# Attention: the softmax's shift worked out in PSUM with scalar operands, and the loop over four images written out

## The chip, the cores and the metric

The kernel runs on one NeuronCore of a Trainium2 chip, as one program. The metric is the time of an execution on the device in microseconds. A core has five engines that run side by side and meet at semaphores: TensorE (PE), VectorE (DVE), ScalarE (ACT), GpSimd (POOL) and SyncE (SP, which here issues DMAs). They work on SBUF; TensorE writes its results to PSUM, in eight banks, from where VectorE and ScalarE read them.

## The reference

One block of a network on eight images of 16 x 16 tokens with 256 channels, in float32. First attention within each row and within each column of an image, then a mixture of experts, two of eight for each token:

```python
    q = jnp.einsum('bhwd,ed->bhwe', x, Wq) + bq      # k and v likewise
    r_qk = jnp.einsum('bhwd,bhkd->bhwk', q, k) - gw[0] * _dist(w, x.dtype)
    r_attn = jax.nn.softmax(r_qk, axis=-1)
    r_out = jnp.einsum('bhwk,bhkd->bhwd', r_attn, v)
    c_qk = jnp.einsum('bhwd,bgwd->bwhg', q, k) - gw[0] * _dist(h, x.dtype)
    c_attn = jax.nn.softmax(c_qk, axis=-1)
    c_out = jnp.einsum('bwhg,bgwd->bhwd', c_attn, v)
    return jnp.einsum('bhwd,ed->bhwe', r_out + c_out, Wo) + bo
...
    x = x + _L0_conv_ref(_ln_c(x), ...)
    t = _to_tokens(x)
    t = t + _L0_ffn_ref(_ln_t(t), gate_w, w1, w2, w3)
```

A softmax of scores s subtracts each row's maximum before the exponential. Here that shift is kept in the form cq - (s_max + cq), where cq is the part of the scores that a query adds to all its keys: the kernel's scores leave cq out, and adding and subtracting it rounds the shift as the reference's own maximum is rounded.

## The kernel before

The program has three stages: the attention over the eight images, the routing of the 2048 tokens to the experts, and the experts' tiles of 128 tokens. Every engine has its own instruction list, written by hand; nothing is scheduled by a planner. Engines meet at counting semaphores, and on VectorE and GpSimd an operation that reads what the one before it wrote waits on a semaphore of its own engine too (`Chain.link`, semaphores `chain_dve` and `chain_pool`).

The attention is a pipeline over images. `phase1` (L328) calls each engine's `step(i, par, lags)` for i = 0 to 10; a step works on image i (NOW: normalise, transpose, the query and value products), image i - 1 (LAST: the scores S in PSUM bank 4, the softmax), image i - 2 (OLD: probabilities times values, residual, moments of the second normalisation) and image i - 3 (OLDEST: second normalisation, gate matmuls, stores). An image has 256 tokens, two blocks of 128 (M2 = 2). Steps 0 to 3 and 8 to 10 are written out; steps 4 to 7 are a loop `Fori(2, B // 2)` of two passes with two steps each, in which the counts to wait for are worked out in registers.

What a step does around the change, by engine and line of the profile:

- TensorE: transposes of the probabilities (`bank<-ident,prob`) and of the normalised image (`bank<-ident,xn`), S (`bank<-..,qT_..`), probabilities times values, the query product (`m_hi`), the value product (`vo_hi`), then the gate matmuls (`bank<-gateT,xn2T`), which wait for ScalarE's copy xn2T.
- VectorE: pT_lo and xnT_lo (L809, L777), then the scores with their bias and maximum (L829 for columns, L832 for rows; s_max has two columns for each of the two blocks), s_top (L839), s_neg (L840), the residual x_sb (L847), the moments st and mv (L739, L742), the inverse sums p_inv (L859), the probabilities prob (L861, L865), qT_lo (L872), cq and v_lo (L877, L878).
- ScalarE: the exponentials with s_neg as bias (L639, L641), whose sums p_inv waits for; then xn2T.
- GpSimd: ve and rstd (L503, L504) from VectorE's moments, then 512-column passes over SBUF: the second normalisation xn2 (L513, L515), the first normalisation of the next image xn (L474, L476), and x_sb plus a bias (L482).

The two operations that the change replaces, on VectorE, each 128 x 4:

```python
const = cq[:].broadcast_to([P, M2, 2])
ch.link(nc.vector.tensor_tensor(s_top[:], s_max[:], const, ALU.add))
nc.vector.tensor_tensor(s_neg[:], const, s_top[:], ALU.subtract).then_inc(smax_ready, 1)
```

Of the kernel before, what the change touches and what calls it, by code (L numbers as in the profile page):

```python
# [21 lines left out]
P = 128  # L22
B, H, W, D = 8, 16, 16, 256
# [5 lines left out]
M2 = IMG // P  # L29
# [28 lines left out]
PAIR = 2  # L58
PAIRS = K * TT // PAIR

DVE_LINKS = 5
POOL_LINKS = 4

ALU = mybir.AluOpType
ACT = mybir.ActivationFunctionType
# [36 lines left out]
def build(nc, x, Wq, bq, Wk, bk, Wv, bv, Wo, bo, sigma, gate_w, w1, w2, w3, out):  # L102
# [4 lines left out]
    with ctx:  # L107
        def sb(name, shape, dt=F32, stack=ctx):
            return stack.enter_context(nc.sbuf_tensor(name, shape, dt))
# [45 lines left out]
        def sb1(name, shape, dt=F32):  # L155
            return sb(name, shape, dt, ph1)
# [44 lines left out]
        cq = sb1("cq", [P, M2, 1])  # L201
        s_row = sb1("s_row", [P, M2, P])
        s_col = sb1("s_col", [P, M2, IMG])
        s_max = sb1("s_max", [P, M2, 2])
        s_top = sb1("s_top", [P, M2, 2])
        s_neg = sb1("s_neg", [P, M2, 2])
        p_row = sb1("p_row", [P, M2, P])
        p_col = sb1("p_col", [P, M2, IMG])
# [92 lines left out]
        XT, Q, V, S, PT, O, G = bank[0], bank[1], bank[2:4], bank[4], bank[5], bank[6], bank[7]  # L301
# [2 lines left out]

        UP, HT, Y, XG = bank[0:2], bank[2:4], bank[4], bank[5]

        def apart(eng):


            eng.sem_inc(waited_apart, 1)  # L310
# [9 lines left out]
        def rows2(i):  # L320

            return bass.ds(i * M2, M2)


        NOW, LAST, OLD, OLDEST = 1, 2, 4, 8
        START = 16

        def phase1(eng, step, ch=None, links=0):  # L328


            step(0, 0, NOW)
            step(1, 1, NOW | LAST)
            step(2, 0, NOW | LAST | OLD)
            step(3, 1, NOW | LAST | OLD | OLDEST | START)
            done = ch.n if ch else 0
            with eng.Fori(2, B // 2) as pair:
                if ch:
                    ch.start((pair - 2) * (2 * links) + done)
                step(pair * 2, 0, NOW | LAST | OLD | OLDEST)
                step(pair * 2 + 1, 1, NOW | LAST | OLD | OLDEST)  # L340
                assert not ch or ch.n == 2 * links
            if ch:
                ch.start(done + (B - 4) * links)
            step(B, 0, LAST | OLD | OLDEST)
            step(B + 1, 1, OLD | OLDEST)
            step(B + 2, 0, OLDEST)
# [101 lines left out]
        def _(pool):  # L448
            ch = Chain(pool, chain_pool, apart)
# [88 lines left out]
            pool.wait_ge(ln1_stats, 1)  # L538
            rstd1_of(slice(0, 2 * M2))
            pool.sem_inc(first_rstd, 1)  # L540
            phase1(pool, step, ch, POOL_LINKS)


            pool.wait_ge(gw_ready, 1)
# [188 lines left out]
        def _(dve):  # L733
            ch = Chain(dve, chain_dve, apart)
# [12 lines left out]
            def rest_moments(n):  # L747
                dve.wait_ge(x_in[min(n + 1, 2)], 16)
                apart(dve)
                part = rest_part(n)  # L750
                moments(range(part.start, part.stop), lambda t: x_sb[:, t, :], st1, mv1, ln1_stats)
# [22 lines left out]
            def norm_lo(i, par):  # L774

                dve.wait_ge(x_hi, i + 1)
                nc.vector.tensor_tensor(xnT_lo[par][:], XT[:].rearrange("p (c t) -> p c t", c=KC),  # L777
                                        xnT_hi[par][:].bitcast(F32), ALU.subtract).then_inc(x_lo, 1)
# [27 lines left out]
            def step(i, par, lags):  # L806
                if lags & OLD:
                    dve.wait_ge(pt_hi, i - 1)
                    nc.vector.tensor_tensor(pT_lo[:], PT[:].rearrange("p (c t) -> p c t", c=M2), pT_hi[:].bitcast(F32),  # L809
                                            ALU.subtract).then_inc(pt_lo, 1)  # L810
                if lags == OLDEST:
                    dve.wait_ge(last_rstd, 1)
                    dve.wait_ge(xn2_stored[1 - par], (i + par - 2) * 8)
                    for m in range(M2):
                        last = nc.vector.tensor_scalar(xn2[1 - par][:, m, :], x_sb[:, (i - 3) * M2 + m, :], mv2[1 - par][:, m, 0:1],
                                                       rstd2[:, m:m + 1], ALU.subtract, ALU.mult)
                    last.then_inc(xn2_ready, 1)
                    first_lo(4, 8)
                if lags == OLD | OLDEST:
                    first_lo(2, 3)  # L820
                if lags & NOW and lags & LAST:
                    norm_lo(i, par)
                if lags & LAST:
                    dve.wait_ge(s_mm, i)
                    apart(dve)
                    if lags == NOW | LAST:
                        dve.wait_ge(bias_ready, 2)
                    for m in range(M2):
                        nc.vector.tensor_tensor_reduce(out=s_col[:, m, :], in0=S[:, m * IMG:(m + 1) * IMG], in1=col_bias[:, m, :],  # L829
                                                       scale=1.0, scalar=-3e38, op0=ALU.add, op1=ALU.max,  # L830
                                                       accum_out=s_max[:, m, 1:2])
                        ins = nc.vector.tensor_tensor_reduce(out=s_row[:, m, :], in0=S[:, m * IMG + m * P:m * IMG + (m + 1) * P],  # L832
                                                             in1=row_bias[:], scale=1.0, scalar=-3e38, op0=ALU.add, op1=ALU.max,
                                                             accum_out=s_max[:, m, 0:1])
                    ch.link(ins)
                    dve.wait_ge(v_lo_ready, i)

                    const = cq[:].broadcast_to([P, M2, 2])
                    ch.link(nc.vector.tensor_tensor(s_top[:], s_max[:], const, ALU.add))  # L839
                    nc.vector.tensor_tensor(s_neg[:], const, s_top[:], ALU.subtract).then_inc(smax_ready, 1)  # L840
                if lags in (NOW | LAST, NOW | LAST | OLD):
                    rest_moments(i)
                if lags & OLD:
                    dve.wait_ge(o_mm, i - 1)
                    dve.wait_ge(xb_ready, i - 1)
                    view = x_sb[:, rows2(i - 2), :]
                    nc.vector.tensor_tensor(view, O[:].rearrange("p (t d) -> p t d", t=M2), view, ALU.add).then_inc(x2_ready, 1)  # L847
                    dve.wait_ge(x2_ready, i - 1)
                    apart(dve)

                    moments(range(M2), lambda m: x_sb[:, bass.ds((i - 2) * M2 + m, 1), :].rearrange("p t d -> p (t d)"),
                            st2, mv2[par], ln2_stats)
                if lags == OLD | OLDEST:
                    first_lo(3, 4)
                if lags & LAST:
                    dve.wait_ge(p_exp, i)
                    if not lags == NOW | LAST:
                        dve.wait_ge(p_t, i - 1)
                    ch.link(nc.vector.reciprocal(p_inv[:], p_sum[:]))  # L859
                    for m in range(M2):  # L860
                        ins = nc.vector.tensor_scalar(prob[:, m, :], p_col[:, m, :], p_inv[:, m, 1:2], None, ALU.mult)  # L861
                    ch.link(ins)
                    for m in range(M2):
                        own = prob[:, m, m * P:(m + 1) * P]
                        ins = nc.vector.scalar_tensor_tensor(own, p_row[:, m, :], p_inv[:, m, 0:1], own, ALU.mult, ALU.add)  # L865
                    ins.then_inc(p_ready, 1)
                    if not lags & NOW:
                        first_lo(0, 2)
                if lags & NOW:
                    dve.wait_ge(q_hi, i + 1)  # L870
                    for c in range(KC):
                        ins = nc.vector.scalar_tensor_tensor(qT_lo[:, c, :], Q[:, c * IMG:(c + 1) * IMG], qbias[:, c:c + 1],  # L872
                                                             qT_hi[:, c, :].bitcast(F32), ALU.add, ALU.subtract)
                    ins.then_inc(q_lo, 1)
                    dve.wait_ge(v_hi_ready, i + 1)
                    for m in range(M2):
                        nc.vector.tensor_scalar(cq[:, m, :], V[m][:, D:D + 1], bqk[:], None, ALU.add)  # L877
                        ins = nc.vector.tensor_tensor(v_lo[par][:, m, :], V[m][:, 0:VC], v_hi[par][:, m, :].bitcast(F32), ALU.subtract)  # L878
                    ins.then_inc(v_lo_ready, 1)

            def first_lo(a, b):

                for u in range(a, b):
                    prep_lo_unit(dve, nc.vector, u, u, 0, FT)

            phase1(dve, step, ch, DVE_LINKS)


            def over_experts(ap):
# [449 lines left out]
```

## Time and profile before

| what | value |
|---|---|
| runs of the kernel before | 496.86, 496.86, 495.28 us (median 496.86) |
| the profiled execution | 497.0 us, of which the span of its instructions is 495.2 us |
| busy in the span | PE 453.9 us (92%), PEld 399.5, DVE 297.4 (60%), ACT 209.6, POOL 276.6 |
| mean granted TensorE clock | 0.969 of full speed |
| attention stage | up to about 109 us of the span |
| routing | about 109 to 131 us |
| experts | from 131 us on |

The shares of the whole span are means over three stages with different limits; the change is within the first, so its own stretch is what has to be read. In a group's row, what stands behind the first bar is its busy time and the mean duration of one instruction; a time in square brackets is idle time of the engine just before, with what ended it. PEclk is the TensorE clock granted, as a share of 2.4 GHz, and 0.50 would be 1.2 GHz.

### The profile page before, as it was taken

How to read it: one execution, taken by the hardware profiler on the slowest of the kernel's cores; microseconds unless marked ns; L12 is line 12 of the kernel's file. 1: busy time of each engine (PE TensorE's matmuls, PEld its weight loads, DVE VectorE, ACT ScalarE, POOL GpSimd, SP SyncE). 2: the span in 40 equal slices, each digit the busy share in tenths (PEclk: the TensorE clock that was granted, in tenths of full speed). 3: DMA queues.
4: the chain of work that ended last, by engine and by line, in shares of the span. 5: the costliest groups of instructions: out<-in, count | busy, mean ns of one | idle time of the engine just before them, and what ended most of it. 6: DMA issues, size and time to landing. Idle time of an engine off the chain costs nothing.

```text
span 495.2 us, 10197 instructions
## 1 busy us (share of the span) xinstructions
PE 453.9 (92%) x2895; PEld 399.5 (81%) x2896; DVE 297.4 (60%) x796; ACT 209.6 (42%) x560; POOL 276.6 (56%) x321
## 2 busy tenths in 40 slices
PE   5987989886899999999999999999999999999990
PEld 4977989874688888888878888888888888888880
DVE  2688998879866466376437644664764376443440
ACT  1143554652255355355325533553553265323320
POOL 7176576321358568667736772686577367723221
PEclk9698998999999999999999999999999999999995
DMA  7801111149148467556515751665575101211210
GB/s 221 322 1 45 58 50 64 64 111 198 34 97 149 86 107 114 118 97 118 118 32 95 116 116 32 101 114 120 99 117 116 32 11 32 32 33 21 32 21 11
DMA packets 81287, 42.75 MB, mean 86 GB/s; under 512 B 60808, under 2 KB 79120, under 8 KB 81008
## 3 DMA queue, kind: packets, MB, share of 16 engines
q1 hardware_dynamic: 73728, 32.64, 30.0%
q0 software_dynamic: 7088, 9.84, 11.5%
q8 instruction: 9, 0.15, 0.1%
q14 instruction: 14, 0.11, 0.1%
q10 hardware_dynamic: 448, 0.01, 0.1%
HBM read 33.30 MB, written 9.18 MB: 86 GB/s over the span
## 4 chain that ended last, share of the span: by engine, by line
PE 70%; DVE 13%; issue 6%; POOL 4%; DMA 3%; ACT 2%; DVEq 1%; SPq 0%; POOLq 0%
PE bank L1050 60%; PE bank L1047 9%; DMA wo_sb<-in_L_conv_Wo_dram 2%; POOL w_lo L392 2%; DVE s_col L829 1%; POOL out_dram L577 1%; DVE st L739 1%; DMA xg<-normed_tokens,gather_idx 1%; DVE s_neg L840 1%; POOL w2T_lo L392 1%; DVE prob L865 1%; ACT p_col L639 1%; DVE prob L861 1%; DVE s_top L839 1%; ACT p_row L641 1%
## 5 line engine op out<-in xcount | busy, mean ns | idle before, releaser
L1050 PE MATMUL bank<-w_hi,xgT_hi 128*128 128x512 f32 x288 | 122.8, 426 | 4.2 <-issue 4.0
L1050 PE MATMUL bank<-w_lo,xgT_hi 128*128 128x512 f32 x288 | 114.1, 396 | 0.0
L1050 PE MATMUL bank<-w_hi,xgT_lo 128*128 128x512 f32 x288 | 113.4, 394 | 0.0
L982 DVE TENSOR_TENSOR hid<-bank,gated 128x256 f32<-128x256 f32 x144 | 60.1, 417 | 79.3 <-ACT gated L699 79.3
L699 ACT ACTIVATE gated<-bank 128x256 f32<-128x256 f32 x144 | 55.4, 385 | 114.3 <-PE bank L1050 114.0
L986 DVE TENSOR_TENSOR hT_lo<-bank,hT_hi 128x256 fp32r<-128x256 f32 x144 | 59.7, 415 | 67.0 <-ACT hT_hi L703 67.0
L577 POOL DMA_INDIRECT out_dram<-y_sb,scatter_idx x36 | 58.0, 1612 | 74.4 <-DVE y_sb L993 56.1
L1050 PE MATMUL bank<-w2T_hi,hT_hi 128*128 128x256 f32 x288 | 87.0, 302 | 0.9 <-DVE hT_lo L986 0.9
L703 ACT ACTIVATE hT_hi<-bank 128x256 fp32r<-128x256 f32 x144 | 54.9, 382 | 75.4 <-PE bank L1047 75.4
L392 POOL TENSOR_TENSOR w_lo<-wT,w_hi 128x512 fp32r<-128x512 f32 x56 | 78.5, 1720 | 10.7 <-ACT w_hi L681 10.7
L1050 PE MATMUL bank<-w2T_lo,hT_hi 128*128 128x256 f32 x288 | 81.0, 281 | 0.0
L1050 PE MATMUL bank<-w2T_hi,hT_lo 128*128 128x256 f32 x288 | 80.9, 281 | 0.0
L1050 PEld LDWEIGHTS bank<-w_hi,xgT_lo 128*128 128x128 f32 x288 | 54.0, 188 | 12.7
L1050 PEld LDWEIGHTS bank<-w_hi,xgT_hi 128*128 128x128 f32 x288 | 54.4, 189 | 11.3 <-issue 6.1
L1007 DVE STREAM_TRANSPOSE wT<-raw 128x512 f32<-128x512 f32 x84 | 56.7, 694 | 9.3 <-issue 8.9
L1050 PEld LDWEIGHTS bank<-w_lo,xgT_hi 128*128 128x128 f32 x288 | 54.6, 190 | 4.8
L1050 PEld LDWEIGHTS bank<-w2T_hi,hT_hi 128*128 128x128 f32 x288 | 54.7, 190 | 2.7 <-DVE hT_lo L986 1.2
L1050 PEld LDWEIGHTS bank<-w2T_lo,hT_hi 128*128 128x128 f32 x288 | 54.7, 190 | 1.5
L1047 PE MATMUL bank<-ident,hid 128*128 128x128 f32 x288 | 54.9, 272 | 0.8 <-DVE hid L982 0.8
L1050 PEld LDWEIGHTS bank<-w2T_hi,hT_lo 128*128 128x128 f32 x288 | 54.4, 189 | 0.0
L561 POOL DMA_INDIRECT xg<-normed_tokens,gather_idx x36 | 36.6, 1016 | 30.0 <-POOL gather_idx L565 29.1
L1047 PEld LDWEIGHTS bank<-ident,hid 128*128 128x128 f32 x288 | 39.0, 140 | 15.7 <-DVE hid L982 1.7
(215 smaller groups left out, 732.1 us busy)
## 6 DMA issues: line engine op xcount, KB each, us to landing
raw<-in_L_ffn_w_dram SPq DMA_DIRECT2D x84, 256.0 KB, 5.0
raw<-in_L_ffn_w_dram SPq DMA_DIRECT2D x3, 1024.0 KB, 13.5
out_dram<-x_sb SPq DMA_DIRECT2D x8, 256.0 KB, 2.1
normed_tokens<-xn SPq DMA_DIRECT2D x8, 256.0 KB, 2.2
x_sb<-in_x_dram SPq DMA_DIRECT2D x2, 512.0 KB, 7.0
x_sb<-in_x_dram SPq DMA_DIRECT2D x1, 1024.0 KB, 11.5
xg<-normed_tokens,gather_idx POOLq DMA_INDIRECT x36
out_dram<-y_sb,scatter_idx POOLq DMA_INDIRECT x36, 3.8
```

Of the source, the lines that this page charges most:

```text
L392: ns.tensor_tensor(prep_dst(u, w13_lo[par], w2T_lo[par]), prep_src(u, banks), prep_dst(u, w13_hi[par], w2T_hi[par]).bitcast(F32), ALU.subt ...
L561: pool.indirect_dma_start(out=xg[:], out_offset=None, in_=xn2_dram, in_offset=bass.IndirectOffsetOnAxis(ap=idx, axis=0)).then_inc(gathered ...
L577: pool.indirect_dma_start(out=out, out_offset=bass.IndirectOffsetOnAxis(ap=scatter_idx[:, 0:1], axis=0), in_=y_sb[:], in_offset=None, comp ...
L639: nc.scalar.activation(p_col[:, m, :], s_col[:, m, :], ACT.Exp, bias=s_neg[:, m, 1:2], accum_out=p_sum[:, m, 1:2])
L641: last = nc.scalar.activation(p_row[:, m, :], s_row[:, m, :], ACT.Exp, bias=s_neg[:, m, 0:1], accum_out=p_sum[:, m, 0:1])
L699: nc.scalar.activation(gated[q % 2][:], UP[q % 2][:, 0:QW], ACT.Silu).then_inc(silu_ready, 1)
L703: nc.scalar.activation(hT_hi[q][:], HT[q % 2][:, 0:QW].rearrange("p (c t) -> p c t", c=QC), ACT.Copy).then_inc(hT_hi_ready, 1)
L982: nc.vector.tensor_tensor(hid[q % 2][:], UP[q % 2][:, QW:2 * QW], gated[q % 2][:], ALU.mult).then_inc(hid_ready, 1)
L986: nc.vector.tensor_tensor(hT_lo[q][:], HT[q % 2][:, 0:QW].rearrange("p (c t) -> p c t", c=QC), hT_hi[q][:].bitcast(F32), ALU.subtract).the ...
L1007: nc.vector.transpose(dst, src).then_inc(prep_t, 1)
L1047: return nc.tensor.transpose(ps, src, ident[0:n, 0:n])
L1050: return nc.tensor.matmul(ps, lhsT, rhs, start=start, stop=stop)
```

## The change

Two edits. In VectorE's step, s_top in SBUF is replaced by TOP, the first four columns of S's own PSUM bank, whose scores have been read by then. For each of the two blocks a `tensor_scalar` computes TOP = (s_max + cq) x -1, with cq as a per-partition scalar operand, and a second one s_neg = TOP + cq. In `phase1`, the loop over two pairs of images is written out as four steps, for all engines, so that the counts are constants.

```diff
-        s_top = sb1("s_top", [P, M2, 2])
...
+        TOP = [S[:, 2 * m:2 * m + 2] for m in range(M2)]
...
-        def phase1(eng, step, ch=None, links=0):
+        def phase1(eng, step):
...
-            done = ch.n if ch else 0
-            with eng.Fori(2, B // 2) as pair:
-                if ch:
-                    ch.start((pair - 2) * (2 * links) + done)
-                step(pair * 2, 0, NOW | LAST | OLD | OLDEST)
-                step(pair * 2 + 1, 1, NOW | LAST | OLD | OLDEST)
-                assert not ch or ch.n == 2 * links
-            if ch:
-                ch.start(done + (B - 4) * links)
+            for i in range(4, B):
+                step(i, i % 2, NOW | LAST | OLD | OLDEST)
...
-                    const = cq[:].broadcast_to([P, M2, 2])
-                    ch.link(nc.vector.tensor_tensor(s_top[:], s_max[:], const, ALU.add))
-                    nc.vector.tensor_tensor(s_neg[:], const, s_top[:], ALU.subtract).then_inc(smax_ready, 1)
+                    for m in range(M2):
+                        ins = nc.vector.tensor_scalar(TOP[m], s_max[:, m, :], cq[:, m, :], -1.0, ALU.add, ALU.mult)
+                    ch.link(ins)
+                    for m in range(M2):
+                        ins = nc.vector.tensor_scalar(s_neg[:, m, :], TOP[m], cq[:, m, :], None, ALU.add)
+                    ins.then_inc(smax_ready, 1)
```

VectorE in step 4, the first step of the loop, before, from the last maximum on (`L92`, `L739` and `L847` with ISA or REGISTER_ALU set a register for a wait):

```order
L832 ISA s_row,s_max<-bank,row_bias 128x128
L832 ISA s_max 128x1
L92 ISA
L839 TENSOR_TENSOR s_top<-s_max,cq 128x4
L92 REGISTER_ALU
L840 TENSOR_TENSOR s_neg<-cq,s_top 128x4
L847 ISA
L847 TENSOR_TENSOR x_sb<-bank,x_sb 128x512
L739 BN_STATS st<-x_sb 128x6
L739 ISA
L739 BN_STATS st<-x_sb 128x6
L92 REGISTER_ALU
```

And in the changed kernel, where `bank` is TOP (line numbers are 5 to 8 lower there):

```order
L824 ISA s_row,s_max<-bank,row_bias 128x128
L824 ISA s_max 128x1
L831 TENSOR_SCALAR bank<-s_max,cq 128x2 x2
L834 TENSOR_SCALAR s_neg<-bank,cq 128x2 x2
L842 TENSOR_TENSOR x_sb<-bank,x_sb 128x512
L731 BN_STATS st<-x_sb 128x6 x2
L734 BN_AGGR mv_0<-st 128x2 x2
```

Four two-column operations stand where two four-column ones stood, in the same place, and the register operations between are gone; all other operations keep their order.

VectorE at the end of step 3 and the start of step 4, before:

```order
L877 TENSOR_SCALAR cq<-bank,bqk 128x1
L878 TENSOR_TENSOR v_lo<-bank,v_hi 128x258
L336 UNCONDITIONAL_BRANCH
L336 ISA
L809 TENSOR_TENSOR pT_lo<-bank,pT_hi 128x512
L776 REGISTER_ALU
L777 TENSOR_TENSOR xnT_lo<-bank,xnT_hi 128x512
```

And in the changed kernel:

```order
L872 TENSOR_SCALAR cq<-bank,bqk 128x1
L873 TENSOR_TENSOR v_lo<-bank,v_hi 128x258
L801 TENSOR_TENSOR pT_lo<-bank,pT_hi 128x512
L769 TENSOR_TENSOR xnT_lo<-bank,xnT_hi 128x512
L821 ISA s_col,s_max<-bank,col_bias 128x256
```

The branch into the loop and the register operation ahead of xnT_lo are gone, on VectorE as on the other engines.

## Rows read from the trace of the kernel before

**Rows 1.** The chain of waits from 24 to 106 us, grouped by line, shares.
```profile
by line: PE bank L1050 20.6%; issue 9.8%; PE bank L1047 7.1%; DVE s_col L829 6.4%; DVE st L739 5.2%; DVE s_neg L840 4.8%; DVE prob L865 4.5%; ACT p_col L639 4.5%; DVE prob L861 4.1%; DVE s_top L839 3.8%; ACT p_row L641 3.8%; DVE x_sb L847 3
```

**Rows 2.** Groups by line, 0 to 210 us: count | busy us, mean ns | idle before.
```profile
L839 DVE TENSOR_TENSOR s_top<-s_max,cq 128x4 f32<-128x4 f32 x8 | 3.2, 405 | 0.3
L840 DVE TENSOR_TENSOR s_neg<-cq,s_top 128x4 f32<-128x4 f32 x8 | 5.5, 690 | 0.3
```

**Rows 3.** VectorE in order of time: start, us, line, operation [idle before <- releaser].
```profile
38.69 0.16 DVE L839 TENSOR_TENSOR s_top<-s_max,cq 128x4 f32<-128x4 f32 x1
38.89 0.16 DVE L840 TENSOR_TENSOR s_neg<-cq,s_top 128x4 f32<-128x4 f32 x1
39.01 1.41 DVE L739 BATCH_NORM_STATS2 st<-x_sb 128x6 f32<-128x256 f32 x4
...
60.66 0.75 DVE L739 BATCH_NORM_STATS2 st<-x_sb 128x6 f32 x2 [0.53 <-DVE x_sb L847]
...
67.21 0.76 DVE L839 TENSOR_TENSOR s_top<-s_max,cq 128x4 f32<-128x4 f32 x1
68.00 1.22 DVE L840 TENSOR_TENSOR s_neg<-cq,s_top 128x4 f32<-128x4 f32 x1
69.14 0.68 DVE L847 TENSOR_TENSOR x_sb<-bank,x_sb 128x512 f32 x1
69.97 0.75 DVE L739 BATCH_NORM_STATS2 st<-x_sb 128x6 f32 x2 [0.15 <-DVE x_sb L847]
...
71.15 0.18 DVE L859 RECIPROCAL p_inv<-p_sum 128x4 f32<-128x4 f32 x1
...
72.02 0.61 DVE L865 SCALAR_TENSOR_TENSOR prob<-p_row,p_inv,prob 128x128 f32<-128x128 f32 x2
```

**Rows 4.** GpSimd in order of time, the same columns.
```profile
66.91 1.05 POOL L476 TENSOR_TENSOR xn<-xn,rstd 128x512 f32<-128x512 f32 x1 [0.26 <-POOL xn L474]
67.91 1.29 POOL L482 TENSOR_TENSOR x_sb<-x_sb,bo_bc 128x512 f32 x1
71.32 0.22 POOL L503 TENSOR_SCALAR ve<-mv 128x2 f32<-128x2 f32 x1 [2.12 <-DVE mv L742]
...
72.71 1.04 POOL L513 TENSOR_TENSOR xn<-x_sb,mv 128x512 f32<-128x512 f32 x1 [0.37 <-POOL rstd L504]
```

**Rows 5.** VectorE: step 5's next rows, then min/median/max ns by line.
```profile
72.55 0.87 DVE L872 SCALAR_TENSOR_TENSOR qT_lo<-bank,qbias,qT_hi 128x256 fp32r<-128x256 f32 x2
73.34 0.21 DVE L877 TENSOR_SCALAR cq<-bank,bqk 128x1 f32<-128x1 f32 x1
73.46 0.41 DVE L878 TENSOR_TENSOR v_lo<-bank,v_hi 128x258 fp32r<-128x258 f32 x1
...
L872 DVE SCALAR_TENSOR_TENSOR qT_lo<-bank,qbias,qT_hi x16: 473/476/484, 25.4 to 91.5; 128x256 fp32r<-128x256 f32 x16
L877 DVE TENSOR_SCALAR cq<-bank,bqk x16: 205/208/219, 26.6 to 92.4; 128x1 f32<-128x1 f32 x16
```

**Rows 6.** ScalarE's first exponential of step 5 in order of time.
```profile
69.26 0.51 ACT L639 ACTIVATE p_col<-s_col,s_neg 128x256 f32<-128x256 f32 x1 [4.25 <-DVE s_neg L840]
```

**Rows 7.** TensorE: the gate matmuls of steps 5 and 7, and what follows.
```profile
71.65 1.06 PE L1050 MATMUL bank<-gateT,xn2T 128*128 128x8 f32 x8 [1.13 <-ACT xn2T L624]
...
90.55 0.96 PE L1050 MATMUL bank<-gateT,xn2T 128*128 128x8 f32 x8
91.36 0.64 PE L1047 MATMUL bank<-ident,prob 128*128 128x128 f32 x4
```

**Rows 8.** Stretches: us, PE, PEld, DVE, ACT, POOL busy (x), PEclk, DMA, GB/s.
```profile
44.00:48.00 4.00, 3.77 (x20) 3.77 (x21) 3.13 (x9) 1.20 (x2) 3.46 (x5) 0.59 0.15 52
...
62.00:71.00 9.00, 8.33 (x68) 8.02 (x68) 8.59 (x27) 4.19 (x15) 6.42 (x7) 1.00 0.11 36
...
82.00:86.00 4.00, 4.00 (x22) 4.00 (x23) 2.85 (x8) 1.46 (x4) 3.33 (x3) 0.57 0.18 61
```

**Rows 9.** VectorE's first operation on S in step 7.
```profile
86.19 0.42 DVE L829 CUSTOM_DVE_ANT_0 s_col<-bank,col_bias 128x256 f32<-128x256 f32 x1 [1.25 <-PE bank L1050]
```

**Rows 10.** Waits from 212 to 260 us: total us, times, longest us.
```profile
PE bank L1050 <- issue: 0.9, 1, 0.9
```

More of the change, by code:

```diff
@@ L59 @@
 PAIRS = K * TT // PAIR
-DVE_LINKS = 5
-POOL_LINKS = 4
 ALU = mybir.AluOpType
@@ L540, in _ @@
             pool.sem_inc(first_rstd, 1)
-            phase1(pool, step, ch, POOL_LINKS)
+            phase1(pool, step)
             pool.wait_ge(gw_ready, 1)
@@ L884, in first_lo @@
                     prep_lo_unit(dve, nc.vector, u, u, 0, FT)
-            phase1(dve, step, ch, DVE_LINKS)
+            phase1(dve, step)
             def over_experts(ap):
```

## The prediction

> **What bounds the kernel now.** The chain of waits, read over the attention stage (24 to 106 us) and grouped by line, comes first [rows 1]. It goes through TensorE, VectorE and ScalarE in turn, and 3.8% and 4.8% of it, 3.1 and 3.9 us of 82, lie on L839 and L840, two operations of four columns each. The groups by line say how long these two are busy: 3.2 and 5.5 us in eight executions each [rows 2]. So 7.0 of their 8.7 us are on the chain; a stage that is bound by VectorE pays for nearly all of it.
>
> Why a four-column operation takes 405 or 690 ns on the mean is read from VectorE in order of time [rows 3]. In step 2 each takes 0.16 us, and from the start of s_top to the start of what follows it is 0.32 us (38.69 to 39.01). In step 5 they take 0.76 and 1.22 us, and the same stretch is 1.93 us (67.21 to 69.14). GpSimd's rows of that moment show what they wait for [rows 4]: its pass L476 runs from 66.91 to 67.96, and s_top ends at 67.97; its pass L482 runs from 67.91 to 69.20, and s_neg ends at 69.22. Both VectorE operations have two inputs in SBUF, as both GpSimd passes do, and each ends with the pass that it met. Other VectorE operations run beside such a pass without growing [rows 5]: qT_lo (PSUM, one SBUF tensor, one SBUF scalar) starts at 72.55, cq (PSUM and one SBUF scalar) at 73.34, both across GpSimd's pass at 72.71, and over all sixteen executions they stay at 473 to 484 and 205 to 219 ns.
>
> Behind s_neg, ScalarE's four exponentials start at once (69.26) and p_inv follows at 71.15 [rows 3, 6]; VectorE's residual and moments fill the same 2 us. TensorE is the engine beside it: in step 5 it sits idle 1.13 us for xn2T before the gate matmuls, and these take 0.81 us when nothing is waited for (90.55 to 91.36), 0.25 less than the 1.06 of the row with the wait [rows 7]. So a step can get about 1.4 us shorter before TensorE alone sets its length.
>
> **What the change removes.** The two operations' unstalled cost is 16 x 0.16 = 2.6 us; the stall is 3.2 + 5.5 - 2.6 = **6.1 us** [rows 2, 3]. It lies in few steps: 1.93 - 0.32 = 1.6 us in step 5, about as much in each of steps 1, 4 and 6, little elsewhere. Net of the 0.3 us that the new form adds (below), step 5 gets 1.3 us shorter, within the 1.4, so I let TensorE take nothing of it.
>
> Does the stall go? TOP = -(s_max + cq) reads one SBUF tensor and one SBUF scalar and writes PSUM; s_neg = TOP + cq reads PSUM and one SBUF scalar. The second has cq's own kinds of operand, which do not stall. The first has qT_lo's SBUF side (one tensor, one scalar), which does not either; no row shows a VectorE write to PSUM. I take all 6.1 us as gone; the other end is none of it.
>
> A rule of the Trainium skill bears on this, and it cuts both ways. SBUF — State Buffer, section "Who interferes with whom", says that a VectorE instruction with two SBUF inputs contends with a GpSimd instruction that reads SBUF, that one with a single SBUF input does not, and that `tensor_scalar`, the new form, can itself enter a two-port mode that does. By VectorE: DVE Perf Modes, section "What auto-detection actually checks", that mode wants source and destination both in SBUF, and each new operation has one side in PSUM. By the first sentence the sum keeps 6.1 us, by the bare listing of `tensor_scalar` it loses them; the rows of s_top and qT_lo agree with the first.
>
> **What it adds.** Four operations of two columns in place of two of four. Where the source is PSUM I take cq: 0.21 us long, the next start 0.12 us behind it (73.34 to 73.46) [rows 5]; for the unseen SBUF-to-PSUM form the same length with starts 0.10 apart. Then TOP's second half ends at 0.10 + 0.21 = 0.31, the wait on it costs the 0.04 us between s_top's end and s_neg's start [rows 3], s_neg's halves start at 0.35 and 0.47, and the next operation at 0.60, against 0.32 now; s_neg ends at 0.68, against 0.36. That is 0.30 us more a step, 8 x 0.30 = **2.4 us**. Cheapest, each pair costs one more start spacing of about 0.08: 0.16 x 8 = 1.3 us. Dearest, nothing overlaps: 4 x 0.21 + 0.04 = 0.88, 0.56 x 8 = 4.5 us. The value is near the middle since cq's spacing is measured. The work that used to hide it is none: s_neg is on the chain in every step that VectorE bounds.
>
> **What writing out the loop gives.** Register operations disappear from all engines. One place costs time: in step 4 the moments start 0.53 us after the residual, in step 5 0.15 [rows 3]. **0.4 us**, on VectorE. The jump back itself, between steps 5 and 6, shows nothing to gain: no engine idles there on issue in the views in order of time. No queue is passed by anything: the order on every engine is the same, only constants replace registers, so no DMA moves against another.
>
> **What follows from it.** In step 7 the granted clock falls: 0.57 over 82 to 86 us, where 62 to 71 shows 1.00 [rows 8]. At that mixture of 1.2 and 2.4 GHz the S matmuls are late and VectorE waits 1.25 us for them (86.19) [rows 9]. Ahead of the fall TensorE had an idle gap before the gate matmuls in each of steps 4 to 6, as the 1.13 us of step 5 [rows 7]. With the stall gone these gaps nearly close, so I expect the level to stay at 2.4 GHz there and the wait to vanish: **1.3 us**. The other end is that it falls just the same: 0. The earlier fall, 0.59 over 44 to 48 us [rows 8], follows a longer idle time that has another cause (VectorE's extra moments in step 2, the four at 39.01), and stays.
>
> Behind the attention stage, routing and the experts begin when it ends and are a chain of their own, so the whole shift reaches the end.
>
> **The sum**, against the profiled execution's own 497.0 us (span 495.2 and 1.8 around it; the median of the runs is 496.86, 0.1 lower): 497.0 - 6.1 + 2.4 - 0.4 - 1.3 = **491.6 us**, 1.1% faster. With the cheapest form it is 490.5, with the dearest 493.7. Faster or slower by 0.5% (2.5 us) is what a measurement of this kernel can tell.
>
> **The rivals.**
> 1. *The clock falls anyway*, in step 7 or in another step that now has a different rhythm. For it: the fall at 44 us, and that the gaps of steps 4 and 5 were followed by no fall, so little decides it. Against: gaps get shorter. 491.6 + 1.3 = 492.9 us.
> 2. *The stalls stay*, since the scalar operand counts as a second SBUF input or the write to PSUM waits too. Against: qT_lo and cq. Then only the added cost and the register gap remain: 497.0 + 2.4 - 0.4 = 499.0 us, 0.4% up, not to be told from no change.
> 3. *Slower: prob meets GpSimd's pass.* L865 also has two SBUF inputs. In step 5 its two halves run from 72.02 to 72.63, and GpSimd's next pass (L513, 1.04 us) starts at 72.71, 1.4 us after ve, which starts with the moments' end [rows 3, 4]. Prob hangs on p_inv, so on ScalarE; GpSimd's pass hangs on VectorE's moments. Today both are done at about the same time. If s_neg's end slips against the residual's start by 0.3 us, the second half of prob starts behind L513 and waits out a pass; from 0.6 us on both halves wait, one pass each: 2.1 us in each of steps 3 to 8, 12.5 us, and 504.1 us. With one half it is 6.2 us and 497.8. By my working s_neg's end slips against the next start by 0.04 us (0.68 - 0.36 against 0.60 - 0.32), well short.
> 4. *The experts' code lies elsewhere.* TensorE's program grows, and each change of expert has an issue wait such as 0.9 us [rows 10]. Should each of seven cost 0.5 us more, 495.1 us. The Trainium skill, Runtime: NRT & Kernel Launch, section "Instruction fetch mechanics", has taken branches forcing a fetch when the target is outside the current window; no row here shows which of these waits are of that kind.
>
> **How the numbers follow.** Forecast 0.47; rival 1 0.25; rival 2 0.09; rival 3 0.08 (half of it with one half of prob, no slower than 0.5%); rival 4 0.07; the new operations dearer than my dearest bound (above 494.4) 0.04. Faster by over 0.5%, below 494.4: the forecast, rival 1 and a third of rival 4, 0.74. Slower by over 0.5%, above 499.4: half of rival 3 and a little of rival 2, 0.06. Within: 0.20. The forecast's own range is 490.0 to 493.7; taking in rival 1 and most of rival 4, and leaving out 2 and 3, it is 490.0 to 495.2.
>
> **What would show it.** TOP at about 0.2 us and s_neg at 0.21 in all eight steps, beside a GpSimd pass too; s_top's place to the next start about 0.6 us; steps 4 to 6 about 1.3 us shorter each; no idle time of TensorE over 0.3 us before the gate matmuls; granted clock 1.00 through steps 5 to 8; L865 still at 0.35 each. The prediction is wrong if TOP stretches beside a pass, if prob does, or if the attention stage ends 5 us earlier and the span doesn't.

## The result and the profile after

The changed kernel takes 492.15 us (median of six runs, 490.79 to 493.94); the kernel before, beside it on the same chip, 496.75 us (494.36 to 497.90). The ratio is 0.992, 95% interval 0.990 to 0.994. Ten more runs on the chip of the second series of experiments gave 492.64 us against 496.20, ratio 0.994 (0.992 to 0.996). So it is 0.6 to 0.8% faster. The forecast was 1.1% (491.6 us, range 490.0 to 495.2): side and range hold, the size is at the generous end.

The groups by line of the profiled execution (490.8 us, span 489.0) answer to [rows 2]. s_top has become the line with `bank` as its output, since TOP lies in the S bank; lines stand 5 to 8 lower than before.

```profile
L834 DVE TENSOR_SCALAR s_neg<-bank,cq 128x2 f32<-128x2 f32 x16 | 2.8, 215 | 0.3
L831 DVE TENSOR_SCALAR bank<-s_max,cq 128x2 f32<-128x2 f32 x16 | 2.8, 218 | 0.3
```

One source line alone gives minimum, median and maximum in ns over its sixteen executions:

```profile
L831 DVE TENSOR_SCALAR bank<-s_max,cq x16: 210/219/224, 28.6 to 89.0; 128x2 f32<-128x2 f32 x16
L834 DVE TENSOR_SCALAR s_neg<-bank,cq x16: 207/216/221, 29.0 to 89.4; 128x2 f32<-128x2 f32 x16
```

Not one of them stretches. In steps 2, 7 and 8 GpSimd has no pass in progress at that place, in the other five it has. Step 5 shows it, VectorE first, then GpSimd in the same stretch; compare [rows 3, 4].

```profile
64.37 0.35 DVE L831 TENSOR_SCALAR bank<-s_max,cq 128x2 f32<-128x2 f32 x2
64.75 0.35 DVE L834 TENSOR_SCALAR s_neg<-bank,cq 128x2 f32<-128x2 f32 x2
65.02 0.68 DVE L842 TENSOR_TENSOR x_sb<-bank,x_sb 128x512 f32<-128x512 f32 x1
65.84 0.75 DVE L731 BATCH_NORM_STATS2 st<-x_sb 128x6 f32<-128x256 f32 x2
...
67.91 0.61 DVE L860 SCALAR_TENSOR_TENSOR prob<-p_row,p_inv,prob 128x128 f32<-128x128 f32 x2
```

```profile
63.83 1.04 POOL L468 TENSOR_TENSOR xn<-xn,rstd 128x512 f32<-128x512 f32 x1 [0.18 <-POOL xn L466]
64.83 1.29 POOL L474 TENSOR_TENSOR x_sb<-x_sb,bo_bc 128x512 f32<-128x512 f32 x1
...
68.40 1.04 POOL L505 TENSOR_TENSOR xn<-x_sb,mv 128x512 f32<-128x512 f32 x1 [0.20 <-POOL rstd L496]
```

TOP starts inside L468's pass and s_neg runs beside L474's, and from TOP to the residual it is 0.65 us, where s_top to the residual was 1.93. Prob's two halves end at 68.52, inside the pass that begins at 68.40, and keep their 0.61 us: they had started before it.

The chain of waits from 24 to 100 us answers to [rows 1]:

```profile
by line: PE bank L1045 9.4%; ACT p_col L631 8.6%; DVE s_col L821 7.6%; issue 7.5%; DVE prob L856 6.6%; DVE prob L860 6.5%; DVE qT_lo L867 6.2%; ACT p_row L633 6.2%; DVE v_lo L873 5.3%; PE bank L1042 4.8%; DVE st L731 4.8%; DVE pT_lo L801 3.
```

TensorE's share has gone from 27.7% (its two lines) to 14.2%: steps 4 to 7 are now mostly a chain of VectorE and ScalarE. From step 4 to step 7 a step takes 8.2 us (TOP at 56.16, 64.37, 72.56, 80.75), where steps 4 and 5 of the kernel before took 9.5 each (L839 at 57.75, 67.21 and 76.68). TensorE in stretches, answering to [rows 8] (busy and its count, granted clock, DMA share, GB/s):

```profile
40.00:44.00 4.00, 1.36 (x7) 0.78 0.20 68
44.00:48.00 4.00, 4.00 (x29) 0.79 0.23 72
62.00:71.00 9.00, 9.00 (x77) 1.00 0.17 58
78.00:84.00 6.00, 6.00 (x52) 1.00 0.26 87
```

The fall of the clock in step 7 is gone, the one at 44 us is still there. Ahead of the gate matmuls of step 5 (67.54) TensorE shows no idle where it had 1.13 us [rows 7].

```profile
67.54 1.06 PE L1045 MATMUL bank<-gateT,xn2T 128*128 128x8 f32 x8
```

### The profile page after: what moved, and what is told of

Read it like the earlier page. It is cut to its first block, busy times and chain, and to the rows that moved or that the text cites. A ratio compares the mean times of both kernels' runs of the same rounds, so it can differ in the third digit from the quotient of the medians.

```text
span 489.0 us, 10066 instructions
## 1 busy us (share of the span) xinstructions
PE 449.8 (92%) x2895; PEld 396.4 (81%) x2896; DVE 294.5 (60%) x812; ACT 208.8 (43%) x560; POOL 276.0 (56%) x321
## 4 chain that ended last, share of the span: by engine, by line
PE 74%; DVE 15%; issue 3%; ACT 3%; DMA 2%; POOL 1%; SPq 0%; DVEq 0%; POOLq 0%
PE bank L1045 65%; PE bank L1042 10%; DMA wo_sb<-in_L_conv_Wo_dram 2%; ACT p_col L631 1%; DVE s_col L821 1%; DVE prob L856 1%; DVE prob L860 1%; DVE qT_lo L867 1%; ACT p_row L633 1%; DVE v_lo L873 1%; DVE st L731 1%; DVE gates1h L960 1%; DVE pT_lo L801 1%; DVE bank L831 1%; DVE xnT_lo L769 1%
```

## The experiments

All were timed against the kernel before on the same chip, e1 to e4 in one series, e5, e6 and the repetition in a second, e8, e10 and e12 in a third. The attention stage can be compared without the setup by the time from the first shift operation of step 1 to the first operation of routing (`top`): 29.42 to 109.61, 80.2 us before, and 28.60 to 103.65, 75.1 us in the changed kernel. The profiled pair so differs by 5.1 us there; 0.8 us of its 6.2 us of span lies ahead of the change.

| kernel | us | ratio to before, 95% |
|---|---|---|
| e1, the loop written out alone | 494.10 | 0.996 (0.994 to 0.998) |
| e2, PSUM and scalar operands alone | 491.61 | 0.991 (0.988 to 0.994) |
| e3, changed kernel with TOP in SBUF | 498.21 | 1.005 (1.003 to 1.008) |
| e4, two tensor_tensor, TOP in PSUM | 490.44 | 0.989 (0.987 to 0.992) |
| e5, changed kernel, TensorE kept busy in step 2 | 490.11 | 0.988 (0.986 to 0.991) |
| e6, one operation, SBUF to SBUF | 495.20 | 0.999 (0.997 to 1.001) |
| the changed kernel again | 492.64 | 0.994 (0.992 to 0.996) |
| e8, e4 with TensorE kept busy | 489.13 | 0.986 (0.984 to 0.988) |
| e10, no shift operation, TensorE kept busy | 485.75 | 0.980 (0.978 to 0.982) |
| e12, kernel before, TensorE kept busy in step 2 | 495.45 | 0.998 (0.996 to 1.001) |

### e1 and e2: which half of the change

e1 (lines of before in the changed kernel):

```diff
-for m in range(M2): ins = nc.vector.tensor_scalar(TOP[m], s_max[:, m, :], cq[:, m, :], -1.0, ALU.add, ALU.mult)
-...
+const = cq[:].broadcast_to([P, M2, 2])
+ch.link(nc.vector.tensor_tensor(s_top[:], s_max[:], const, ALU.add))
+nc.vector.tensor_tensor(s_neg[:], const, s_top[:], ALU.subtract).then_inc(smax_ready, 1)
```

> The loop over four images is written out, but s_top and s_neg stay as they were: four columns each, two inputs in SBUF. Theory (the two operations' stalls beside GpSimd's passes were the cost, and writing out the loop gave 0.4 us): s_top still 0.76 us and s_neg about 1.2 us in steps 4 to 6, their means near 405 and 690 ns over eight executions, the gap ahead of step 4's moments down from 0.53 to 0.15 us, time 0.4 to 0.5 us below the kernel before, ratio 0.999. The clock's fall at 82 to 86 us and VectorE's wait of 1.25 us for S in step 7 should still be there, since TensorE's idle gaps ahead of the gate matmuls of steps 4 to 6 are still there. Rival (the gain comes from constants in the place of registers on all engines): 492 to 493 us, ratio 0.992.

e2 is the reverse: the kernel before, its loop kept, with the four operations of the change.

> The four tensor_scalar operations through PSUM alone; the loop and its registers stay. Theory: no stall, both lines at about 215 ns a piece in all steps, first TOP to the next operation 0.65 us; 6.1 us less of stalls and 2.7 us more of new form, 3.4 us, with the wait for S in step 7 (1.3 us) gone too 4.7 us: ratio 0.990 to 0.993. The gap of 0.53 us ahead of step 4's moments stays. Rival (the loop gives the gain): ratio 0.998 to 1.000. If the clock falls in step 7 with the loop still there, the ratio is 0.993 and the written-out loop is part of what keeps the clock up.

e2 gives the whole gain, 4.5 us. e1 gives 2.0 us (0.9 to 3.0) by itself, more than the 0.4 to 0.5 expected, and the two don't add up. The profiled execution of e1 was the longest of its runs (497.30 us), so it can't show where the 2.0 us come from. It does show that the steps that stall are not fixed:

```profile
L832 DVE TENSOR_TENSOR s_neg<-cq,s_top 128x4 f32<-128x4 f32 x8 | 3.4, 425 | 0.3
L831 DVE TENSOR_TENSOR s_top<-s_max,cq 128x4 f32<-128x4 f32 x8 | 3.3, 415 | 0.3
```

The pair is busy for 6.7 us in place of 8.7: in that execution step 5, which pays 1.6 us in [rows 3], met no pass. It came to that place late: prob had stretched in step 4 (its rows stand under e8), the granted clock fell to 0.59 over 64 to 68 us, and S was 1.10 us late in step 5. What the 2.0 us of e1's median are stays open. The gap of 0.53 us in step 4 [rows 3], which I had put down to registers, is gone in e1 and in e2 too, where the loop is still there: in e2 the residual starts at 56.25 and the moments at 57.08, as closely as in a step without a gap. It shows only where the loop stands and step 4 stalls, in the kernel before and in e12 (0.53 in both); why is not shown.

### e3, e4 and e6: what makes an operation wait for GpSimd

```diff
 # e3: TOP in SBUF, the rest as changed
-TOP = [S[:, 2 * m:2 * m + 2] for m in range(M2)]
+TOP = [s_top[:, m, :] for m in range(M2)]
 # e4: four columns at once, TOP in PSUM
+ch.link(nc.vector.tensor_tensor(TOP, s_max[:], const, ALU.add))
+nc.vector.tensor_tensor(s_neg[:], const, TOP, ALU.subtract).then_inc(smax_ready, 1)
```

> As the changed kernel, but TOP is a tile in SBUF, so that its two operations read one SBUF tensor and one SBUF scalar and write SBUF, and s_neg's two do the same. Theory one (two tensor inputs in SBUF make the stall; where the result goes doesn't matter): all four stay below 0.2 us in steps 1, 4, 5 and 6 beside GpSimd's passes, first TOP to the next operation 0.5 to 0.6 us, time equal to the changed kernel or up to 1 us less, ratio to before 0.990 to 0.992. Rival (PSUM on one side is what frees the operation): TOP or s_neg stretches to 0.5 to 1.2 us in steps 1, 4, 5 and 6 and ends with a pass of GpSimd, 4 to 6 us of stall again, ratio 0.998 to 1.003. By the Trainium skill, VectorE: DVE Perf Modes, section What auto-detection actually checks, that would be a two-port mode, which wants source and destination both in SBUF.

> As the changed kernel, but with the two tensor_tensor operations of four columns: the first has both inputs in SBUF and writes its result to PSUM, the second reads it there beside one input in SBUF. Theory one (two SBUF inputs stall): the first stretches in steps 1, 4, 5 and 6 to 0.5 to 0.8 us or more and ends with a pass of GpSimd, the second stays at about 0.2 us in all steps; stall about 2 to 3 us in place of 6.1, new form 0.05 us a step dearer than before: ratio 0.991 to 0.995. Rival (PSUM on one side frees it): neither stretches, 0.4 us from the first to the next operation, about 2 us below the changed kernel, ratio 0.988. Rival (the form tensor_tensor stalls whatever its operands): both stretch, ratio 0.999.

e4 in step 1, VectorE and then GpSimd:

```profile
29.11 0.82 DVE L831 TENSOR_TENSOR bank<-s_max,cq 128x4 f32<-128x4 f32 x1
29.97 0.16 DVE L832 TENSOR_TENSOR s_neg<-cq,bank 128x4 f32<-128x4 f32 x1
```

```profile
28.87 1.04 POOL L468 TENSOR_TENSOR xn<-xn,rstd 128x512 f32<-128x512 f32 x1 [0.18 <-POOL xn L466]
29.87 1.30 POOL L474 TENSOR_TENSOR x_sb<-x_sb,bo_bc 128x512 f32<-128x512 f32 x1
```

The first has two inputs in SBUF and writes PSUM: it ends at 29.93, with the pass that it met (29.91). The second, with one input in SBUF and one in PSUM, runs inside the next pass and takes its 0.16 us. Over eight steps the first is busy 2.9 us (five of them stretched, 0.23 to 0.82), the second 1.3, none stretched. So with a tensor_tensor the number of inputs in SBUF decides, not the output. The stall is 1.6 us (2.9 less 8 x 0.16), not the 2 to 3 expected. Where no pass is met it is 0.29 us from the first to the residual (80.51 to 80.80), in place of the changed kernel's 0.64 to 0.65, and e4's ratio is lower, 0.989 against the changed kernel's 0.992 and 0.994, with an interval that overlaps the first of these and not the second.

e3 in step 1, and TOP's line over all steps:

```profile
29.41 1.74 DVE L832 TENSOR_SCALAR s_top<-s_max,cq 128x2 f32<-128x2 f32 x2
31.18 0.36 DVE L835 TENSOR_SCALAR s_neg<-s_top,cq 128x2 f32<-128x2 f32 x2
```

```profile
L832 DVE TENSOR_SCALAR s_top<-s_max,cq x16: 216/232/1340, 29.4 to 95.3; 128x2 f32<-128x2 f32 x16
```

```profile
28.83 1.04 POOL L469 TENSOR_TENSOR xn<-xn,rstd 128x512 f32<-128x512 f32 x1 [0.18 <-POOL xn L467]
29.83 1.29 POOL L475 TENSOR_TENSOR x_sb<-x_sb,bo_bc 128x512 f32<-128x512 f32 x1
```

Here my theory falls. There is one tensor input and one scalar, and still the pair of halves lasts until 31.15, through the rest of one pass and the whole of the next (31.12). The one difference to the changed kernel is that TOP lies in SBUF. Its sixteen halves are busy for 7.3 us where the changed kernel's take 2.8, s_neg starts when the passes are over and takes its 0.22 us, and the kernel is 0.5% slower than before, a little beyond the rival's 0.998 to 1.003. e6 says the same of another kernel:

```diff
 # e6: scores negated in the reduce (scale -1.0, min), exponentials with scale=-1.0
-(both loops of tensor_scalar)
+ins = nc.vector.tensor_scalar(s_neg[:, m, :], s_max[:, m, :], cq[:, m, :], cq[:, m, :], ALU.subtract, ALU.add)
```

> The changed kernel with the scores negated when they are biased (a minimum in place of the maximum, the exponentials with scale -1), so that s_neg comes from one tensor_scalar of two columns per block with cq as both scalars, SBUF to SBUF; TOP and the wait on it are gone. Same computation with signs turned. Theory (tensor_scalar from SBUF to SBUF meets GpSimd's passes, as TOP did when it lay in SBUF: 7.3 us busy in place of 2.8): the halves stretch in four or five of the eight steps up to 1.3 us and end with a pass, about 4.4 us of stall, against 0.38 us a step saved (3.0 us): 1.4 us above the changed kernel, ratio to before 0.994 to 0.997. Rival (only the pair of operations together met the passes): no stretching, 3.0 us below the changed kernel, ratio 0.986.

```profile
L830 DVE TENSOR_SCALAR s_neg<-s_max,cq x16: 276/290/1341, 29.1 to 92.4; 128x2 f32<-128x2 f32 x16
```

One operation in place of two, and nothing is left of the gain. The ratio, 0.999, is above the 0.994 to 0.997 expected. The stall is the 4.4 us that had been worked out, but an operation with two scalars takes 0.28 us and not 0.22, so that 2.1 us are saved and not 3.0. One operation that reads its maxima from PSUM was not measured. So there are two ways for a VectorE operation to wait for a pass here: two tensor inputs in SBUF, whatever the output (s_top, e4's first); and a tensor_scalar with input and output both in SBUF (e3, e6). Either side in PSUM frees the second (TOP and s_neg of the changed kernel). The Trainium skill has both, in SBUF — State Buffer, section "Who interferes with whom" (two SBUF inputs; `tensor_scalar` in a two-port mode) and VectorE: DVE Perf Modes, section "What auto-detection actually checks" (that mode wants source and destination in SBUF). e4 agrees with the first, at 0.82 us for an operation that otherwise takes 0.16; e3 and e6 agree with the second, at 1.34 us for 0.22 and 0.28. The traces show the waits; that a two-port mode is behind the second, no trace shows.

### e5, e12 and the repetition: the clock

```diff
 if lags == NOW | LAST:
     keep_warm(WARM_FILL)
+if lags == NOW | LAST | OLD:
+    keep_warm(22)
```

`keep_warm` transposes the identity into the bank of the gate. In step 2 TensorE is otherwise idle for 3.0 us before prob (39.6 to 42.6 us), in step 1 sixteen such transposes stand already.

> The changed kernel with 22 more transposes of the identity into an unused part of bank 7, in step 2 behind the matmuls of V, where TensorE otherwise sits idle for 3.0 us until prob comes (39.6 to 42.6 us). Work is only added. Theory (the clock falls because TensorE idled before): the granted clock of 40 to 48 us, 0.78 and 0.79 in the changed kernel, is 1.00; the transposes of prob and xn at 42.6 take 0.66 and 0.60 us in place of 1.11 and 1.06, S is done before VectorE asks, its wait of 0.78 us in step 3 goes and the wait of 0.16 us before xnT_lo with it: 0.9 us less, ratio to before about 0.990. Rival (the fall comes by time or total work, not from idling): the clock still falls within 40 to 48 us, time as the changed kernel, 0.992.

> The changed kernel once more, beside the others on one chip. If the missing fall of the clock in step 7 belongs to the change, the granted clock is 1.00 over 48 to 90 us again and VectorE doesn't wait for S in step 7; if it was chance, a fall shows in one of the steps 4 to 8 here. Ratio to before 0.990 to 0.994.

> The kernel before with the 22 transposes in step 2 and nothing else. Theory (the fall over 44 to 48 us follows TensorE's idle 2.7 us, and costs VectorE its wait of 1.36 us for S in step 3): granted clock 1.00 over 40 to 52 us, no wait for S in step 3, 1.4 us less, ratio 0.996 to 0.998; the stalls of s_top and s_neg stay, 8 to 9 us busy in all, although the steps may meet other passes. Rival (a wait that ends earlier only moves into the stalls, which end with GpSimd's passes whatever comes before): ratio 0.999 to 1.001.

The granted clock in e5, the first of these rows being the stretch with the transposes:

```profile
40.00:44.00 4.00, 3.42 (x32) 1.00 0.21 68
44.00:48.00 4.00, 4.00 (x36) 1.00 0.20 68
```

The fall is gone (0.78 and 0.79 without the transposes), and with it VectorE's wait for S in step 3. The repetition shows what such a fall is worth. VectorE's waits for S in step 3 and for O in step 8, in the repetition; then the granted clock of that place:

```profile
46.19 0.42 DVE L821 CUSTOM_DVE_ANT_0 s_col<-bank,col_bias 128x256 f32<-128x256 f32 x1 [1.39 <-PE bank L1045]
...
97.93 0.69 DVE L842 TENSOR_TENSOR x_sb<-bank,x_sb 128x512 f32<-128x512 f32 x1 [2.83 <-PE bank L1045]
```

```profile
92.00:96.00 4.00, 3.51 (x22) 0.71 0.17 55
```

In the first profile of the changed kernel these waits were 0.78 and 1.34 us, and in e5 none and 1.34. The wait for S is not the whole price of the fall in step 3. In the first profile the transposes of prob and xn ahead of S are slow already (1.11 and 1.06 us, in e5 0.66 and 0.60), and VectorE loses time before it asks for S. From TOP to TOP step 3 takes 11.19 us in the first profile, 11.34 in the repetition and 9.85 in e5, so the fall costs 1.3 to 1.5 us. In step 8 the repetition loses 1.5 us more than the first profile. With 0.3 us at the wait for the logits ahead of routing (0.63 for 0.32), this accounts for its stage of 77.0 us against 75.1.

The fall in step 7 is absent in both profiles of the changed kernel and in e5; the one in step 8 is there in the repetition alone of these three, and also in e1, e2 and e12. e5 is 2.5 us below the repetition, 2.9 us by the stage (74.1 against 77.0: 1.5 in step 3 and 1.5 in step 8), not the 0.9 that I expected from the first profile, where step 8 was undisturbed. That the transposes of step 2 keep step 8 at 2.4 GHz is not shown: one profile without a fall there doesn't settle it, and e12 has the transposes and the fall.

e12 puts the same transposes into the kernel before. Its stretches behind them, and VectorE in steps 3 and 4:

```profile
44.00:48.00 4.00, 4.00 (x37) 1.00 0.20 68
48.00:52.00 4.00, 3.02 (x26) 1.00 0.19 66
52.00:56.00 4.00, 3.98 (x26) 0.74 0.00 0
```

```profile
47.73 0.62 DVE L840 TENSOR_TENSOR s_top<-s_max,cq 128x4 f32<-128x4 f32 x1
48.38 1.21 DVE L841 TENSOR_TENSOR s_neg<-cq,s_top 128x4 f32<-128x4 f32 x1
...
56.98 0.42 DVE L830 CUSTOM_DVE_ANT_0 s_col<-bank,col_bias 128x256 f32<-128x256 f32 x1 [1.08 <-PE bank L1051]
```

The clock stays up, VectorE comes to step 3's shift earlier, and there it now meets both passes, the first of which it had come too late for (47.29 to 48.33 and 48.29 to 49.57). From s_top to the residual it is 1.78 us (47.73 to 49.51) where step 3 of the kernel before has 0.50 (49.72 to 50.22), some 0.2 of it stall. Then TensorE idles for that stall, its clock falls at 52 us, and S is late in step 4. The 1.4 us are gone before step 5. So in this execution the stalls took back what was gained ahead of them. It was one of the longest of e12's twelve (497.09 us); the ratio, 0.998, can't be told from 1 and by itself decides between neither of the two expectations.

Later stretches of e12 bear on the prediction's clock:

```profile
84.00:88.00 4.00, 4.00 (x36) 1.00 0.25 85
96.00:100.00 4.00, 2.95 (x20) 0.79 0.00 1
```

TensorE's gaps before the gate matmuls of steps 5 and 6 are there as in the kernel before (1.14 and 0.88 us, there 1.13 [rows 7] and 0.90), and still step 7 has no fall. Of the five profiled kernels that stall (before, e1, e3, e6, e12) only the kernel before has it. In e12 a fall comes in step 8, where O is 2.83 us late.

### e8 and e10: what is left at this place

> The two tensor_tensor operations of four columns with TOP in PSUM, together with the 22 transposes in step 2: the two edits that each came out below the changed kernel, joined. Theory (VectorE's pair of operations and the late S of step 3 are separate costs): the pair takes 0.32 to 0.33 us in steps that meet no pass, no fall of the clock over 40 to 48 us, VectorE waits for S in step 8 alone; ratio to before 0.984 to 0.987, some 488.7 us. Rival (TensorE, whose rows in the steps 4 to 7 already show no idle, is the bound below 8 us a step): no better than the better of the two alone, 0.988.

e8 joins e4 and e5. It measures 489.13 us (0.986), as expected, though its interval meets those of e4 and e5; only the last step waits for S. But step 4 takes 9.0 us from its first shift operation to that of step 5, where step 6 takes 7.9. VectorE and GpSimd there:

```profile
56.55 0.18 DVE L852 RECIPROCAL p_inv<-p_sum 128x4 f32<-128x4 f32 x1 [0.24 <-ACT p_row L634]
...
57.45 1.47 DVE L858 SCALAR_TENSOR_TENSOR prob<-p_row,p_inv,prob 128x128 f32<-128x128 f32 x2
```

```profile
57.73 1.04 POOL L506 TENSOR_TENSOR xn<-x_sb,mv 128x512 f32<-128x512 f32 x1 [0.20 <-POOL rstd L497]
```

This is rival 3 of the prediction, in one step. p_inv waits 0.24 us for ScalarE's exponentials, prob's second half meets the pass, and the two halves end at 58.92 behind the pass's 58.77. They take 1.47 us in place of 0.61. The shorter pair is not needed for it. e1 shows the same in step 4 with the old pair, where p_inv waits 0.24 us too; prob, then GpSimd's pass:

```profile
62.31 1.47 DVE L857 SCALAR_TENSOR_TENSOR prob<-p_row,p_inv,prob 128x128 f32<-128x128 f32 x2
```

```profile
62.60 1.04 POOL L505 TENSOR_TENSOR xn<-x_sb,mv 128x512 f32<-128x512 f32 x1 [0.20 <-POOL rstd L496]
```

In e4's step 4 p_inv waits as long, but the pass starts later against prob (60.52, prob at 60.04), and prob keeps its 0.61 us. What holds p_inv up in step 4 of these kernels is not shown. In the changed kernel all sixteen halves stay at 344 to 353 ns; in its step 5 the second one starts at about 68.18 (its 0.35 us end at 68.52 with the group), 0.2 us ahead of the pass at 68.40. So the margin is small there too.

```diff
 # e10: extremes of the negated scores straight into s_neg, no operation on cq; transposes as in e5
-accum_out=s_max[:, m, 1:2])
+accum_out=s_neg[:, m, 1:2])
```

> The scores negated and their extremes written straight into s_neg, with the 22 transposes: no operation is left between the scores and the exponentials. The adding and subtracting of cq, which cancels but for rounding, is left out. It shows what the place is worth as a whole. If VectorE alone sets the step, 0.60 us a step less than the changed kernel with the transposes: 4.8 us, 485.3 us, ratio 0.978. If TensorE takes over below a period of 7.9 us, which is what a step with the pair of 0.32 us has shown (7.87 and 7.95), idle time of VectorE for S or for O appears in steps 4 to 7 and only 2 to 3 us come through: 487 to 488, ratio 0.982 to 0.984.

e10 comes out between its two cases, at 0.980, 4.1 us below e5 by the ratios. Its chain of waits from 51 to 83 us:

```profile
by line: PE bank L1036 84.4%; PE bank L1033 15.7%
```

VectorE and ScalarE are no longer in it. From step 3 to step 7 the steps take 7.87 to 7.89 us (s_col at 43.77, 51.66, 59.54, 67.41, 75.29), and TensorE is what sets that. The changed kernel's 8.19 lie 0.3 us above this floor, so of the 0.6 us that e10 takes from VectorE's step only half comes through there. In the first two steps and the last two it is 0.4 to 0.8 each against e5. That isn't because VectorE still sets the pace: from 27 to 44 us, too, e10's chain lies on TensorE (63.7% and 35.9% on its two lines), while e5's lies mostly on VectorE and ScalarE.

## Why the prediction came out as it did

**The stalls go: right.** L839 and L840 had 6.1 us of stall, the new lines have none, in the five steps beside passes of GpSimd too. One of the two reasons was wrong. That s_neg is free because it reads PSUM is borne out by e4's second operation. That TOP is free because it has "qT_lo's SBUF side (one tensor, one scalar)" would have held for e3 as well, and e3 stalls: qT_lo reads PSUM beside, and what frees TOP is its output in PSUM.

**What the new form adds: right in kind, a little low.** 0.60 us from first TOP to the next operation was forecast; it is 0.64 to 0.65 in seven steps and 0.82 in step 4, against 0.32 unstalled before: 2.8 us in place of 2.4. (In e2, with the loop in place, step 4 has 0.64 as well.) Stall and new form together, the stretch from the first of the operations to the next one falls from 8.6 to 5.3 us over the eight steps, by 3.2 where the sum has 3.7. TOP's two halves start 0.13 us apart (0.35 less 0.22), not 0.10.

**TensorE's slack of 1.4 us a step: near enough.** Steps 4 and 5 became 1.25 and 1.28 us shorter, as forecast, and by e10's 7.9 us a step the slack is 1.6. Its smaller part, 0.25 us, had set a distance between two starts (0.81) against a duration (1.06), and in the changed kernel the row takes 1.06 without a wait.

**Writing out the loop, 0.4 us: there, for another reason.** The gap in step 4 closes, but e2 closes it too, with the loop in place.

**The clock, 1.3 us: the step that failed, in the median.** "I expect the level to stay at 2.4 GHz there and the wait to vanish" held for step 7 in both profiles, but that the closed gaps are the reason is not shown: e12 keeps the gaps and has no fall there either. The term booked a fall that one execution had. And a fall came up in step 8 in one of the two profiles, 1.5 us, as rival 1 has it ("in another step that now has a different rhythm"). So the first profile shows a gain of 5.1 us in the stage and the repetition 3.2 (80.2 less 77.0), and the medians show 4.6 and 3.6. Without the clock's term, and with the new form as measured, the sum is 6.1 + 0.4 - 2.8 = 3.7 us, which lies between the two. The medians, 492.15 and 492.64 us, lie between the forecast's 491.6 and rival 1's 492.9. That the profiled execution itself, at 490.8 us, comes in below the forecast is in part luck: it was the fastest of six, without a fall in step 8, and 0.8 us of its shorter span lie ahead of the change.

**Rivals 2 to 4.** The stalls didn't stay. Prob met no pass in the changed kernel, and e8 and e1 show that rival 3's mechanism is real and near. The experts' matmuls wait on issue seven times, 4.0 us in all, in the profile of either kernel, so rival 4 added nothing.

## What to carry to other kernels

A small VectorE operation beside GpSimd is to be judged by where its operands lie: two tensor inputs in SBUF, or a tensor_scalar from SBUF to SBUF, may wait out a whole pass (here 0.16 or 0.22 us became 1.2 to 1.3), and one side in PSUM frees the latter. Before a gain ahead of such a place is booked, look whether the stall will take it back, as in e12's profile. A fall of the clock that one execution shows is not yet a cost to book, as it came and went between executions of one kernel. And where TensorE sits near its floor, removing half a microsecond a step from the other engines returns only the distance to that floor.

## What the runs showed of the hardware that was not expected

- Beside GpSimd's passes a tensor_scalar of two columns took up to 1.34 us with its output in SBUF, and at most 0.22 us with the output in PSUM and the same inputs (e3 against the changed kernel).
- A tensor_tensor of four columns that writes PSUM still waits when both its inputs are in SBUF (0.82 us, e4).
- A tensor_scalar of two columns with two scalar operands takes 276 ns at the shortest and 290 in the median in e6, against 216 and 232 in e3 with one scalar and a constant, and 220 and 226 with one scalar.
